# Redistributing the steps of a serial recurrence over the stages of a decoder kernel

## The edit

The numbers of steps per place are changed. The feed-forward stage gets 22 steps an iteration instead of 18, `keys` and `values` 110 each instead of 60, and `cross_layer1` 12 an iteration (six ahead of the copy of `iT`, six ahead of the exponential) instead of 14 in four places. The steps not run by then are put down until 1024 are done. Nothing else is touched.

```diff
--- before.py
+++ after.py
@@ -968,7 +968,7 @@
                 for k, n in cw:
                     C.wait_ge(turned, 1)
                     C.copy(ctxT[0:n, k, :], bank(k)[0:n, 0:B * NCTX]).then_inc(ctxT_done, 1)
-                self.act_more(60)
+                self.act_more(110)
 
             sp()
             pool()
@@ -1455,12 +1455,12 @@
             for j in range(NT + 3):
                 b = j - 1
                 if j >= 7:
-                    R.act_states(9)
+                    R.act_states(11)
                 if on(b):
                     C.wait_ge(f_cR, b + 1)
                     C.activation(g[b % 2][:, :, :], g[b % 2][:, :, :], ACT.Silu).then_inc(f_silu, 1)
                 if j >= 7:
-                    R.act_states(9)
+                    R.act_states(11)
 
         def pool():
             for j in range(NT + 3):
@@ -1611,23 +1611,21 @@
         def act():
             for j in range(LAST + 1):
                 c, sc, f, p = j - 1, j - 4, j - 3, j - 5
-                R.act_states(3)
+                R.act_states(6)
                 if on(c):
                     C.wait_ge(i_tr, c + 1)
                     C.copy(iT[c % 2][:, :], bank(7)[:, 0:D]).then_inc(i_xT, 1)
-                R.act_states(5)
                 if on(f):
                     C.wait_ge(d_tr, f + 1)
                     if f >= 2:
                         C.wait_ge(d_sc, f - 1)
                     C.copy(xT[f % 2][:, :], bank(3)[:, 0:D]).then_inc(d_xT, 1)
-                R.act_states(3)
+                R.act_states(6)
                 if on(sc):
                     C.wait_ge(d_sub, sc + 1)
                     C.activation(s[sc % 4][:, :], s[sc % 4][:, :], ACT.Exp).then_inc(d_exp, 1)
                 w1.act(j)
                 w2.act(j)
-                R.act_states(3)
                 if on(p):
                     C.wait_ge(d_ptr, p + 1)
                     if p >= 2:
```

## What the kernel has to compute

```python
# layer 0: self-attention, cross-attention, feed-forward with convolution
h = silu(depthwise_conv1d(bit_linear(x, w1), conv_w, conv_b))   # 256 -> 1024
x = layernorm(x + bit_linear(h, w2))
# layer 1: recurrence with 64 states
Bu = einsum('bsd,nd->bsn', x, B_w) + B_b
Du = einsum('bsd,ed->bse', x, D_w) + D_b
def step(state, bu_t):
    state = jnp.tanh(state * exp(A) + bu_t)
    return (state, state)
_, states = jax.lax.scan(step, state0, swapaxes(Bu, 0, 1))
x = layernorm(x + einsum('bsn,en->bse', states, C_w) + C_b + Du)
# layer 1: cross-attention over 77 context tokens, 16 heads of 64
x = layernorm(x + softmax(q @ k.T / 8) @ v @ Wo + bo)
# layer 1: feed-forward with GELU
```

## Baseline

| | |
|---|---|
| time, median of 3 | 2584.54 us (2584.07 to 2585.28) |
| profiled execution: its time | 2585.28 us |
| profiled execution: its span | 2583.6 us |
| mean granted TensorE clock | 0.83 |
| PE busy | 1850.4 us (72%) |
| DVE busy | 1883.1 us (73%) |
| ACT busy | 1337.7 us (52%), of which the steps 582.6 us |
| POOL busy | 803.8 us (31%) |

### One profiled run, no edit

How to read it: one execution, slowest core, us unless ns; L and a number is a source line. 1 busy time by engine, 2 the same in 40 slices (tenths; PEclk the granted TensorE clock), 3 DMA queues, 4 the chain that set the end, 5 groups by cost and what they waited for, 6 DMA issues and landing times. The chain is left out here.

```text
span 2583.6 us, 35515 instructions
## 1 busy us (share of the span) xinstructions
PE 1850.4 (72%) x11685; PEld 1174.8 (45%) x11696; DVE 1883.1 (73%) x4634; ACT 1337.7 (52%) x3303; POOL 803.8 (31%) x889
## 2 busy tenths in 40 slices
PE   8759999999478888844444545859999994444444
PEld 4413333333257767733333432545767773223222
DVE  4678888885478889868888883535666664888886
ACT  2106676667124333412877878648888721323322
POOL 2510000000055354323323320005435432444442
PEclk9959999999689999977766775779999997666665
DMA  2011111110100000000000001000000000000000
GB/s 71 17 31 27 29 31 28 30 30 9 52 15 12 28 11 11 5 1 0 1 1 1 1 1 51 13 17 1 17 1 1 1 1 31 9 11 11 13 11 15
DMA packets 42805, 41.50 MB, mean 16 GB/s; under 512 B 16054, under 2 KB 34670, under 8 KB 42622
## 3 DMA queue, kind: packets, MB, share of 16 engines
q1 hardware_dynamic: 42622, 39.23, 5.7%
HBM read 22.03 MB, written 4.19 MB: 10 GB/s over the span
## 5 line engine op out<-in xcount | busy, mean ns | idle before, releaser
L763 ACT ACTIVATE ST<-ST,aexp 128x1 f32<-128x1 f32 x2046 | 582.6, 374 | 53.5 <-PEq L57 53.5
L597 ACT ACTIVATE PT<-PS 128x512 f32<-128x512 f32 x576 | 309.8, 597 | 219.3 <-PE PS L482 188.4
L94 PE MATMUL PS<-ident,j_t 128*128 128x128 f32 x320 | 84.7, 430 | 233.5 <-DVE j_t L155 156.2
L558 DVE CUSTOM_DVE_ANT_0 junk<-PS,maskw 128x128 bf16<-128x128 f32 (+3 forms) x512 | 226.5, 486 | 33.8 <-PE PS L459 33.8
L94 PE MATMUL PS<-ident,X 128*128 128x128 f32 x320 | 76.0, 324 | 214.7 <-DVE X L128 197.4
L459 PE MATMUL PS<-KT,QT 48*128 48x512 bf16 (+3 forms) x768 | 190.2, 351 | 54.1 <-DMA QT<-QS 33.0
L561 DVE TENSOR_REDUCE MX<-PS 128x1 f32<-128x512 f32 x256 | 164.6, 684 | 27.7 <-PE PS L459 24.8
L501 PE MATMUL PS<-PT,VP 128*32 128x256 f32 (+1 forms) x2560 | 184.3, 370 | 0.0
L94 PEld LDWEIGHTS PS<-ident,j_t 128*128 128x128 f32 x320 | 59.3, 218 | 259.0 <-DVE j_t L155 168.7
L123 POOL TENSOR_TENSOR n_rs<-n_ve,neghalf 128x1 f32<-128x1 f32 x96 | 110.3, 1166 | 207.9 <-DVE n_ve L118 207.9
L1561 PE MATMUL PS<-L_xattn_VW,l_pT 112*128 112x256 f32 x704 | 159.4, 382 | 9.3 <-DVE i_xb L1587 6.5
(11 more groups left out here) (297 smaller groups left out, 4504.6 us busy)
## 6 DMA issues: line engine op xcount, KB each, us to landing
KT<-KS SPq DMA_DIRECT2D x192, 32.0 KB, 2.0
QT<-QS SPq DMA_DIRECT2D x192, 32.0 KB, 2.0
xs<-in_x SPq DMA_DIRECT2D x8, 512.0 KB
cx<-in_x SPq DMA_DIRECT2D x32, 128.0 KB, 2.0
out<-j_xn SPq DMA_DIRECT2D x32, 128.0 KB, 1.7
QT<-NMT SPq DMA_DIRECT2D x192, 2.0 KB
f_raw<-in_L_ffn_w SPq DMA_DIRECT2D x2, 1024.0 KB, 5.3
j_raw<-in_L_ffn_w SPq DMA_DIRECT2D x2, 1024.0 KB, 5.1
```

The source lines that it names most:

```text
L94: last = T.transpose(dst[:, i * P:(i + 1) * P], src[:, i * P:(i + 1) * P], idm[:, :])
L558: V.tensor_tensor_reduce(junk[u % 3][:, 0:w * P], bank(u % 3)[:, 0:w * P], maskw[:, BANK - w * P:], 1.0, NEG, ALU.add, ALU.max, MX[i % 2][ ...
L597: C.activation(PT[n % 4][:, 2 * pr + e, 0:w], bank(3 + u % 3)[:, 0:w], ACT.Exp, scale=0.25).then_inc(e_done, 1)
L763: C.activation(self.ST[:, m, t:t + 1], self.ST[:, m, t - 1:t] if t else self.zero[:, :], ACT.Tanh, bias=self.BU[:, m, t:t + 1], scale=self ...
```

## Expected

It took DVE to bound the feed-forward loop and values stage, ScalarE the feed-forward end and keys stage, PE the attention loop; 5.6 + 14.1 + 2 = 21.7 us on 2584.5 gave 2606 us, range 2599 to 2614.

## Measured

The kernel now needs 1.1% more time.

| | before | changed |
|---|---|---|
| time, median of 4 | 2584.91 us (2584.07 to 2593.11) | 2614.32 us (2613.75 to 2617.99) |
| span of the profiled execution | 2583.6 us | 2612.9 us |
| PE busy | 1850.4 us | 1856.3 us |
| ACT busy | 1337.7 us | 1337.4 us |
| mean granted TensorE clock | 0.830 | 0.826 |

The changed kernel takes 1.0108 times the time of before (95% interval 1.0094 to 1.0124). It is slower by about 28 us; the two medians differ by 29.4 us.

What follows compares the result with a forecast made beforehand.

Steps and rivals of the forecast that it cites:

- A step costs 0.558 us and none is removed: Recurrence on ScalarE: one step is two activations, 120 of them took 33.48 us; the change only moves steps.
- The feed-forward loop has room for four more steps: Feed-forward loop: DVE's chain sets the tile; four more steps, 2.23 us, fit ScalarE's 2.84 us idle before each Silu: 0.
- 45 steps become 55: End of the feed-forward stage, behind the last Silu, where ScalarE runs alone: more steps there cost +5.6 us.
- The keys stage becomes bound by ScalarE: Keys stage: 110 steps take 61.4 us and end at 1653.2, after DVE's last copy at 1639.12: +14.1 us.
- 110 steps in the values stage are hidden: Values stage: 110 steps end at 1701.3, before DVE ends the stage at 1711.46: 0.
- PE carries the tile loop: Second cross-attention's tile loop: PE is busy 39.28 of 40 us, so emptying ScalarE gives nothing back in the steady part.
- The loop's first tiles gain about 1 us each: First four attention tiles: 12 steps for 14 give back about 1 us a tile; steps behind the transposed-tile wait lose as much.
- Three more steps ahead of the copy of iT: Attention tile loop: 1.7 us more ahead of PE's residual input stalls PE a few tenths in some 15 tiles: +2 us.
- The way to the other side: Attention loop rival: ScalarE carries the tile, 28 tiles give back 31 us against 19.7 lost: 2573 us; chance of faster 0.05.

## Review

### Why the prediction was right, and where it was mis-sized

The main cause of the 28 us: steps of the recurrence were moved from the second cross-attention's tile loop, in which ScalarE had time for them, to the ends of two stages that then waited for ScalarE (20.6 us of the 29.3 us by which the traced span grew: 5.6 at the end of the feed-forward stage, 15.0 in the keys stage). Of those left in the loop three more were put ahead of the copy of `iT`, which PE's next matmuls need (9.3 us). With the loop's steps put back to their old places, 3 of them ahead of that copy, the kernel was 1.0052 times before instead of 1.0108, and the loop took 378.7 us instead of 388.7.

- *A step costs 0.558 us and none is removed.* Right. 220 activations took 61.27 us, 0.557 us a step. The Trainium skill (ScalarE: Activation LUTs, What ACT_TABLE_LOAD costs) gives 186 ns for an ACTIVATE plus 93 ns for each 128x1 pointer operand and 0.833 ns an element, and an overlap of 93 ns between successive ones. By it, an estimate for two pointer operands and one element is 373 ns, and 280 ns from start to start; the trace agrees, with a median of 372 ns and 279 ns (61.27 us by 220).
- *The feed-forward loop has room for four more steps: 0.* Right: ScalarE's wait ahead of a Silu shrank from 2.7 or 2.8 us to 0.47 us, and the loop did not grow.
- *Behind the last Silu, where ScalarE ends the feed-forward stage, 45 steps become 55: +5.6 us.* Right, from 26.9 to 32.5 us.
- *The keys stage becomes bound by ScalarE: +14.1 us.* Right: 15.0 us in the changed kernel, of which 1.0 us is that the steps started 6.40 us into the stage instead of 5.36. They stand behind the first matmuls, which wait for the load of the context and started 4.46 us into the stage instead of 3.41; in the other four traces that was 3.5 to 4.2 us. With 110 steps in the keys stage alone the next stage began 13.95 us later.
- *110 steps in the values stage are hidden, as DVE ends it.* Right: 72.1 against 72.3 us, with ScalarE idle for 10.85 us at the end.
- *PE carries the tile loop, so emptying ScalarE there gives nothing back.* Right: PE was busy 39.28 of 40 us both with ScalarE busy 34.23 and 11.14 us, and the tile distance with and without steps is 12.65 us.
- *The loop's first tiles gain about 1 us each from fewer steps and lose as much in a wait that steps used to fill.* Nearly: the first two distances were 1.1 us shorter each and the third 1.7 us longer, and the first five came to 1.0 us less.
- *Three more steps ahead of the copy of iT stall PE by a few tenths of a microsecond in some 15 tiles: +2 us.* This is the term that was mis-sized. The mechanism was right, but the tiles 5 to 14 lost 10.7 us. It was not 15 tiles but eight, since the first five are not held by PE and the steps were done by tile 14. Five of the eight lost 0.92 us each and two 0.7, not a few tenths; the 0.92 are 0.83 us by which the matmuls that read the copy started later behind the score matmuls, and 0.10 us by which they took longer (1.13 for 1.03 us). The eighth took 16.53 us instead of 11.91, and about 3 us of these 4.6 come from PE's lower clock in it, which no term covered and whose trigger no run shows. Moving three steps ahead of that copy in the kernel before, with all else as it was, cost the loop 22.7 us, and taking three away from there in the changed kernel brought it back to 377.4 us.

The sum was 21.7 us; the span grew by 29.3 us, and nearly all of the 7.6 us between them is that one term (9.3 for 2). The time, 2614.3 us, lies at the upper bound of the range, 2614 us: the range had just room for a term more than four times its size. The way to the other side, that ScalarE carries the tile and gives time back, did not occur: with 50 steps taken from the loop into the keys stage and nothing else changed, the loop gave back 0.3 us.

### What to carry to other kernels

Filler work on an engine that executes in order is free only as long as the result behind it still comes before another engine needs it. For each place, compare copies plus filler with the time until the other engine needs that input (here 4.30 us of score matmuls: 1.23 us of copy and 1.67 us of steps fit ahead of the next copy, 1.23 and 3.35 us did not), and put the long pieces where the result behind them is needed late, as nine steps in a row ahead of the exponential cost nothing. Where stages end in barriers, fill each only up to the end of its slowest other engine; 50 steps more in the keys stage, where the old 60 had ended before DVE, cost 14 us, and the loop that they were taken from was bound by PE and gave back 0.3 us.

### What the runs showed of the hardware

That PE's clock would fall once more inside the loop was not expected. In the tile from 1791 us on in the changed kernel PE had just waited for 0.97 us and then 2.30 us, and the granted clock fell (busy time of PE, PEld, DVE, ACT, POOL, then PEclk, where 1.00 is 2.4 GHz and 0.50 is 1.2 GHz; the last two rows are stretches inside the second):

```profile
1779.00:1791.00 12.00, 8.79 (x38) 5.28 (x36) 6.29 (x9) 9.79 (x30) 6.56 (x5) 1.00 0.00 1
1791.00:1801.00 10.00, 9.48 (x27) 6.71 (x28) 4.68 (x7) 5.30 (x16) 4.40 (x5) 0.66 0.01 2
1801.00:1811.00 10.00, 9.10 (x40) 5.74 (x39) 5.16 (x9) 5.71 (x17) 6.46 (x3) 1.00 0.00 0
...
1793.00:1798.00 5.00, 5.00 (x12) 3.31 (x12) 3.61 (x5) 3.06 (x11) 0.41 (x1) 0.50 0.00 0
1799.00:1801.00 2.00, 2.00 (x11) 1.77 (x10) 0.80 (x1) 0.78 (x1) 1.38 (x2) 1.00 0.00 0
```

The matmuls in it show it too. First the changed kernel, then the same tile of the kernel before, where the clock stayed at 1.00:

```profile
1791.52 1.62 PE L1543 MATMUL PS<-DwT,i_xT 128*128 128x256 f32 x4 [2.30 <-ACT i_xT L1617]
...
1794.90 6.94 PE L1561 MATMUL PS<-L_xattn_VW,l_pT 112*128 112x256 f32 x22
...
1801.67 1.37 PE L1573 MATMUL PS<-ident,l_s 128*112 128x128 f32 x11
```

```profile
1772.14 1.13 PE L1543 MATMUL PS<-DwT,i_xT 128*128 128x256 f32 x4 [1.63 <-ACT i_xT L1617]
...
1774.51 4.99 PE L1561 MATMUL PS<-L_xattn_VW,l_pT 112*128 112x256 f32 x22 [0.24 <-DVE i_xb L1587]
...
1779.33 1.37 PE L1573 MATMUL PS<-ident,l_s 128*112 128x128 f32 x11
```

From the first of these groups to the last it is 10.15 us against 7.19: the fall cost about 3 us of the 4.6 by which this tile got longer. The kernel before with six steps ahead of the copy shows the same fall in its tile (0.66 from 1778 to 1788 us, a distance of 16.57 us), and the changed kernel with the loop's old places does not (1.00, a distance of 11.90 us).

The length of PE's waits does not explain which kernel falls. These are the same two groups in the changed kernel with three steps ahead of the copy, where PE had waited 0.96 and 2.32 us and the clock stayed at 1.00, and in the kernel before with six steps ahead, where PE had waited 0.97 and 1.62 us, as in the kernel before, and the clock fell:

```profile
1791.48 1.13 PE L1543 MATMUL PS<-DwT,i_xT 128*128 128x256 f32 x4 [2.32 <-ACT i_xT L1617]
...
1793.85 4.99 PE L1561 MATMUL PS<-L_xattn_VW,l_pT 112*128 112x256 f32 x22 [0.24 <-DVE i_xb L1587]
```

```profile
1778.23 1.13 PE L1543 MATMUL PS<-DwT,i_xT 128*128 128x256 f32 x4 [1.62 <-ACT i_xT L1617]
...
1780.84 7.75 PE L1561 MATMUL PS<-L_xattn_VW,l_pT 112*128 112x256 f32 x22
```

Nor does PE's busy time in the 12 us ahead: 8.79 us in the changed kernel, which fell, and 8.13 us with three steps ahead, which did not. Both traces with six steps ahead of the copy have the fall and the four others do not, with one trace of each kernel; what sets it off stays open. The Trainium skill (TensorE: Matmul & The Clock Gate, What's actually happening) has the clock at one of two levels by how busy PE has been. The trace agrees on the two levels, 0.50 from 1793 to 1798 us and 1.00 from 1799 us on; how the fall follows from PE's activity is not shown here.
